# The slots layer's gates and states, row loads, products of zeros and engine orders of a four-layer kernel

**Trace summary.** How to read it: one execution, slowest core, us unless ns; L and a number is a source line. 1 busy time by engine, 2 the same in 40 slices (tenths; PEclk the granted TensorE clock), 3 DMA queues, 4 the chain that set the end, 5 groups by cost and what they waited for, 6 DMA issues and landing times.

```text
span 317.7 us, 5497 instructions; the slowest of 8 cores (313.6 to 317.7 us)
## 1 busy us (share of the span) xinstructions
PE 265.6 (84%) x2014; PEld 148.0 (47%) x2014; DVE 235.9 (74%) x620; ACT 158.7 (50%) x226; POOL 56.3 (18%) x52
## 2 busy tenths in 40 slices
PE   5568799987599999987999967889999999997270
PEld 1235568866254765633664643332433434434250
DVE  4626878689568577785659989897997998655664
ACT  1279773143067156343533165273775768994140
POOL 2760000121501010159940011000000000110211
PEclk9989987599799799997999985997998999999956
DMA  5306520000000000000554000333041000000011
GB/s 121 86 7 119 124 79 3 2 2 3 0 2 0 2 0 1 0 1 2 171 117 110 1 5 0 121 79 74 4 102 38 6 0 4 6 2 0 1 34 33
DMA packets 14471, 11.63 MB, mean 37 GB/s; under 512 B 5086, under 2 KB 12849, under 8 KB 13932
## 3 DMA queue, kind: packets, MB, share of 16 engines
q1 hardware_dynamic: 14444, 11.28, 14.4%
HBM read 8.43 MB, written 2.75 MB: 35 GB/s over the span
## 4 chain that ended last, share of the span: by engine, by line
PE 64%; DVE 20%; ACT 5%; issue 4%; SPq 3%; POOL 1%; DMA 1%; DVEq 0%; POOLq 0%; ACTq 0%
PE psum L666 15%; DVE sa_maxima L1066 8%; PE psum L686 8%; PE psum L1002 8%; PE psum L988 5%; PE psum L972 5%; PE psum L674 2%; SPq L359 2%; ACT sa_probs L930 2%; DVE sa_xn L219 1%; PE psum L1407 1%; PE psum L1339 1%; PE psum L955 1%; PE psum L1347 1%; PE psum L1417 1%
## 5 line engine op out<-in xcount | busy, mean ns | idle before, releaser
L1066 DVE TENSOR_REDUCE sa_maxima<-psum 128x1 f32<-128x512 f32 x128 | 79.4, 679 | 6.7 <-PE psum L972 6.5
L930 ACT ACTIVATE sa_probs<-psum 128x1024 f32<-128x1024 f32 x64 | 62.1, 1026 | 20.1 <-PE psum L988 19.8
L666 PE MATMUL psum<-me_xn_t,weights_up 128*128 128x512 f32 (+1 forms) x104 | 52.6, 638 | 0.7 <-ACT me_xn_t L610 0.7
L988 PE MATMUL psum<-sa_q_rows,sa_k_rows 64*128 64x512 f32 x128 | 31.0, 487 | 9.6 <-DVE sa_maxima L1066 5.0
L1002 PE MATMUL psum<-sa_probs,sa_v_one 128*32 128x512 f32 x256 | 34.0, 640 | 0.1
L622 ACT ACTIVATE me_first<-psum,weights_up_bias 128x512 f32<-128x512 f32 (+1 forms) x26 | 17.6, 685 | 31.5 <-PE psum L666 26.6
L972 PE MATMUL psum<-sa_k_rows,sa_q_rows 62*128 62x512 f32 x128 | 32.9, 472 | 0.5 <-DVE sa_maxima L1066 0.2
L666 PEld LDWEIGHTS psum<-me_xn_t,weights_up 128*128 128x128 f32 (+1 forms) x104 | 18.6, 197 | 19.9 <-issue 15.8
L686 PEld LDWEIGHTS psum<-weights_down,me_hidden 128*128 128x128 f32 (+1 forms) x208 | 25.7, 197 | 4.6 <-issue 3.6
L753 DVE SCALAR_TENSOR_TENSOR me_both<-psum,weights_up_bias,me_first 128x512 f32<-128x512 f32 (+1 forms) x26 | 20.0, 781 | 9.8 <-PE psum L666 4.6
L988 PEld LDWEIGHTS psum<-sa_q_rows,sa_k_rows 64*128 64x128 f32 x128 | 13.3, 192 | 29.4 <-ACT sa_probs L930 10.3
(11 more groups left out here) (248 smaller groups left out, 401.7 us busy)
## 6 DMA issues: line engine op xcount, KB each, us to landing
parts_scratch<-sa_parts SPq DMA_DIRECT2D x4, 512.0 KB, 3.1
sa_q_rows<-parts_scratch SPq DMA_DIRECT2D x16, 128.0 KB
sa_k_rows<-parts_scratch SPq DMA_DIRECT2D x16, 128.0 KB
weights_up<-in_L_ffn_w SPq DMA_DIRECT2D x2, 704.0 KB
weights_down<-in_L_ffn_w SPq DMA_DIRECT2D x1, 704.0 KB
x_res<-in_L_attn_x SPq DMA_DIRECT2D x2, 256.0 KB, 4.3
out<-x_res SPq DMA_DIRECT2D x2, 256.0 KB, 2.3
sa_q_rows<-max_scratch SPq DMA_DIRECT2D x16, 8.0 KB
```

The lines of the kernel that those rows point to most:

```text
L666: pe.matmul(ps[0:size[n], :], up[k][:, n * P:n * P + size[n]], xn_t[:, g % 2, :], start=True, stop=True)\
L930: act.activation(probs[:, unit % UNITS, n % 2 * 2:n % 2 * 2 + 2, n % 4 // 2, :], c.banks.pair_at("s", "b", n, g), ACT.Exp)\
L988: mm = pe.matmul(ps[:, e, :], k_rows[half % SLOTS][rows, pair % HALF_PAIRS, kb * P:(kb + 1) * P], q_rows[half % SLOTS][rows, pair % HALF_P ...
L1066: dve.tensor_reduce(maxima[:, g % 2, column:column + 1], c.banks.at("s", "a", n, g), AX.X, ALU.max)\
```

**Old kernel.**

- time, median of 3: 319.18 us (318.41 to 320.48)
- profiled execution: 319.4 us, span 317.7 us on its slowest core (1)
- cores: 313.6 to 317.7 us, granted clock 0.910 to 0.926
- PE busy: 265.6 us, 84%
- DVE busy: 235.9 us, 74%
- ACT busy: 158.7 us, 50%
- POOL busy: 56.3 us, 18%
- maxima of the attention (L1066, DVE): 79.4 us, 128 of 679 ns
- probabilities (L930, ACT): 62.1 us, 64 of 1026 ns

**Computes.**

```python
# gated slots: 4 heads, K = V = 32, M = 64 slots
q, k, v = swish(x @ Wq), swish(x @ Wk), x @ Wv
f = log_sigmoid(x @ Wf) / 8.0
s = 1.0 - exp(f)
# for each step t
hk = hk * exp(f_t) + k_t (x) s_t
p = softmax((q_t * scale) @ hk)
hv = hv * exp(f_t) + s_t (x) v_t
o_t = p @ hv
# then an RMS norm per head, times g_norm_w, and @ Wo

# softmax attention: 16 heads of 8
attn = softmax(q @ k.T / sqrt(8))
out = attn @ v @ W_out + b_out
```

**Change tried.** The log of the gate, its sign turned, is one Softplus on ScalarE out of PSUM for each pair of tiles (`minus_log`), and the matrices of steps G and D are negated. Step ga is split in two. The states are carried by three scans, (state + add) * decay along the chunks, over 512 elements each (a zero decay between rows ends each run); two ScalarE copies bring the sums of step U from PSUM into their order, and D writes each decay 32 times. The states lie with the chunk as the innermost index, so that steps H and o read them with a stride of 8 elements. Of the four copies of step H two move to VectorE. The upper and the lower part of q and k are stored apart as they are ready, in a layout in which one transfer of 256 KB loads what two of 128 KB did. Steps `fill` are pairs of bfloat16 products of zeros whose result nothing reads: one pair in the first sequence's attention, two in the channel mix. All orders and many banks are new; those of sync, gpsimd and vector, and most of tensor, are left out here.

```diff
@@ ORDERS, cut to the slots layer, the start of the maxima, and the zeros @@
     "scalar": """
-        g0.xt g0.vf0 c0.set g0.vf1 s0.set g0.ln g1.xt g0.q g0.k g0.ga g1.q g0.kt g0.G0 g0.G1 g1.k g1.vf0 g0.D g1.vf1
-        g1.ln g0.H g0.st0 g0.st1 g1.ga g0.eL0 g1.G0 g1.G1 g1.kt g0.eL1 g0.pt0 g1.D g0.pt1 g1.H g1.st0 g0.ont g1.eL0
+        g0.xt g0.vf0 g0.vf1 c0.set g1.xt g0.q g0.k g0.ga0 g0.ga1 g0.D g0.G0 g0.G1 g0.kt g1.vf0 g0.U0 g0.U1 g1.vf1 g0.H
+        g1.q g1.k g1.ga0 g0.st0 g0.st1 g1.G0 g0.eL0 g0.eL1 g1.kt g1.G1 g0.pt0 g1.D g1.ga1 g0.pt1 g1.U0 g1.U1 g1.H
...
     "tensor": """
-        m1.wb9@2 s0.a0@3 s0.a1@0 s0.a2@6 s0.a3@5 s0.a4@4 m1.ua11@7 m1.ua12@3 s0.a5@0 s0.a6@6 s0.a7@7 s0.a8@5 s0.a9@3
-        m1.dn6 m1.ub11@4 s0.a10@0 s0.a11@6 m1.ub12@7 s0.a12@5 s0.a13@3 s0.a14@0 s0.a15@4 m1.wb10@7 m1.wb11@6 m1.dn7
-        m1.dn8 s0.a16@5 s0.a17@3 m1.wb12@0 m1.dn9 s0.a18@2 s0.a19@4 s0.mx0@7 m1.dn10 m1.dn11 m1.dn12 s0.a20@5 s0.a21@6
...
-        c0.k@4 c0.v@3 c0.r@2 c1.xt@2 c1.k@7 c1.r@6 c1.v@7""",
...
+        s0.xt@0 m1.ua6@5 s0.k@7 s0.q@0 m1.wb2@2 m1.wb3@1 m1.wb4@6 m1.dn0@7 m1.dn1 m1.ua7@2 m1.ua8@0 m1.ub8@5 m1.ub9@4
+        m1.ua9@1 m1.dn2 m1.wb5@6 s0.v@0 s0.a0@1 s0.a1@6 s0.a2@2 s0.a3@3 s0.a4@5 m1.ua10@4 m1.ub10@0 s0.a5@1 s0.a6@6
+        s0.a7@4 m1.dn3 m1.dn4 m1.dn5 s0.a8@5 m1.wb6@1 s0.a9@6 s0.a10@2 s0.a11@3 m1.wb7@0 m1.wb8@4 s0.a12@5 m1.ua11@6
...
+        s0.b10@2 s0.a43@0 s0.a44@1 x0.fill0@4 s0.b11@4 s0.b12@6 s0.b13@2 s0.a45@0 s0.a46@4 s0.a47@5 s0.b14@0 s0.a48@6
...
+        c0.r@1 c1.xt@1 x0.fill1@6 x0.fill2@6 c1.k@6 c1.r@7 c1.v@6""",
     "vector": """
-        m1.bo9 s0.v m1.bo10 m1.hi7 m1.hi8 s0.a0 s0.a1 s0.a2 s0.a3 s0.a4 s0.a5 s0.a6 s0.a7 s0.a8 s0.a9 s0.a10 m1.bo11
-        m1.bo12 s0.a11 s0.a12 s0.a13 s0.a14 m1.hi9 s0.a15 m1.hi10 s0.a16 m1.hi11 m1.hi12 s0.a17 s0.mx0 s0.a18 s0.a19
...
+        m1.hi1 m1.bo5 s0.kl m1.hi2 s0.ql m1.bo6 m1.hi3 m1.hi4 m1.bo7 m1.bo8 m1.bo9 m1.hi5 s0.v s0.a0 s0.a1 s0.a2 s0.a3
+        s0.a4 s0.a5 s0.a6 m1.bo10 s0.a7 s0.a8 s0.a9 s0.a10 m1.hi6 m1.hi7 m1.hi8 s0.a11 s0.a12 s0.a13 s0.a14 s0.a15
+        s0.a16 s0.a17 m1.bo11 m1.hi9 s0.a18 s0.a19 s0.a20 s0.a21 s0.a22 s0.a23 s0.mx0 m1.bo12 m1.hi10 m1.hi11 m1.hi12
...
@@ -276,11 +277,18 @@
 
     def vector(dve, name, n, g):
         dve.wait_ge(c.consts, CONSTS)
+        dve.memset(c.nothing[:, :], 0.0).then_inc(c.nothing_set, 1)
         dve.tensor_copy(c.ident_bf[:, :], c.ident[:, :]).then_inc(c.ident_bf_ready, 1)
 
     def tensor(pe, name, n, g):
 
-
+        if name == "fill":
+            unread = c.banks.claim(pe, "x", name, n, g, c.nothing_set, 1)
+            pe.wait_ge(c.nothing_set, 1)
+            zeros = c.nothing[:, :].unsqueeze(1).broadcast_to([P, TILES, P])
+            for _ in range(2):
+                pe.matmul(unread, c.nothing[:, :], zeros, start=True, stop=True)
+            return
         pe.wait_ge(c.ident_bf_ready, 1)
         wide = c.ident_bf[:, :].unsqueeze(1).broadcast_to([P, TILES, P])
@@ -852,24 +860,25 @@
             weights.load(sp, 1)
         if name == "sp":
             for i, part in enumerate(("q", "k")):
-                sp.wait_ge(taken[part], g + 1)
-                sp.dma_start(parts_dram[g, i].rearrange("a c t -> c a t"), parts[:, i, :, :].bitcast(F32)).then_inc(parts_stored, 16)
+                sp.wait_ge((upper, taken)[n][part], g + 1)
+                to = (q_dram[g, :, n].rearrange("e d p t -> e (d p) t"),
+                      k_dram[g, :, :, n].rearrange("e d p t -> (e d) p t"))[i]
+                sp.dma_start(to, parts[:, i, n, :].bitcast(F32)).then_inc(parts_stored, 16)
         if name == "lr":
 
             sp.wait_ge(rows_set, (1, 3, 4)[slot])
-            sp.wait_ge(parts_stored, 32 * (g + 1))
+            sp.wait_ge(parts_stored, 16 * 2 * PARTS * (g + 1))
             if half >= SLOTS:
                 sp.wait_ge(b_filled, B_N // 2 * (half - SLOTS + 1))
-            pairs = slice(n * HALF_PAIRS * SEQ, (n + 1) * HALF_PAIRS * SEQ)
-            q_src, k_src = (parts_dram[g, i].rearrange("a (e d p) t -> e d a (p t)", e=2, d=DH) for i in range(2))
-            of_part = [DH, PARTS, HALF_PAIRS * SEQ]
+            of_half = slice(n * HALF_PAIRS * SEQ, (n + 1) * HALF_PAIRS * SEQ)
             for e in range(2):
-                for a in range(PARTS):
-                    rows = slice(e * PAIR + a * PARTS * DH, e * PAIR + (a + 1) * PARTS * DH)
-                    sp.dma_start(q_rows[slot][rows, :, :].bitcast(F32).rearrange("r p t -> r (p t)"),
-                                 q_src[e, :, a, pairs].unsqueeze(1).broadcast_to(of_part)).then_inc(rows_loaded[slot], 16)
-                    sp.dma_start(k_rows[slot][rows, :, :].bitcast(F32).rearrange("r p t -> r (p t)"),
-                                 k_src[e, :, :, pairs]).then_inc(rows_loaded[slot], 16)
+                rows = slice(e * PAIR, e * PAIR + PRODUCTS)
+                q_src = q_dram[g, e].rearrange("a d p t -> (a d) (p t)")[:, of_half]
+                k_src = k_dram[g, e].rearrange("d b p t -> (d b) (p t)")[:, of_half]
+                sp.dma_start(q_rows[slot][rows, :, :].bitcast(F32).rearrange("r p t -> r (p t)"),
+                             q_src.unsqueeze(1).broadcast_to([PARTS * DH, PARTS, HALF_PAIRS * SEQ])).then_inc(rows_loaded[slot], 16)
+                sp.dma_start(k_rows[slot][rows, :, :].bitcast(F32).rearrange("r p t -> r (p t)"),
+                             k_src.unsqueeze(0).broadcast_to([PARTS, DH * PARTS, HALF_PAIRS * SEQ])).then_inc(rows_loaded[slot], 16)
         if name == "ms":
             quad = QUADS * g + n
             sp.wait_ge(taken["mx"], quad + 1)
@@ -967,7 +976,7 @@
             pair, j, e = n // (2 * TILES), n % (2 * TILES) // 2, n % 2
             half = 2 * g + pair // HALF_PAIRS
             if pair % HALF_PAIRS == 0 and j == 0 and e == 0:
-                pe.wait_ge(rows_loaded[half % SLOTS], 16 * 4 * PARTS * (half // SLOTS + 1))
+                pe.wait_ge(rows_loaded[half % SLOTS], 16 * 2 * PARTS * (half // SLOTS + 1))
             rows = slice(e * PAIR, e * PAIR + ZEROS_END)
             pe.matmul(claim(), q_rows[half % SLOTS][rows, pair % HALF_PAIRS, j * P:(j + 1) * P],
                       k_rows[half % SLOTS][rows, pair % HALF_PAIRS, :], start=True, stop=True).then_inc(filled[name], 1)
@@ -1135,12 +1143,12 @@
         for name, shape in (
             ("q_t", [P, SEQ]), ("k_t", [P, SEQ]), ("kv", [P, TILES, 2, D]),
             ("keep", [P, TILES, SLOTS]), ("write", [P, TILES, SLOTS]), ("write_t", [P, TILES, PAIRS, P]),
-            ("state", [P, CHUNKS - 1, PAIRS, COLS]), ("state_k", [P, CHUNKS - 1, SLOTS])):
+            ("state", [P, PAIRS * HK, CHUNKS]), ("state_v", [P, 2, PAIRS * HK, CHUNKS]), ("state_k", [P, CHUNKS - 1, SLOTS])):
             halves.setdefault(name, []).append(sb(f"{name}{g}", shape))
@@ -1154,12 +1162,11 @@
     xn = sb("xn", [P, TILES, D])
     xn_t = sb("xn_t", [P, SEQ])
     tanh_q, tanh_k = sb("tanh_q", [P, SEQ]), sb("tanh_k", [P, SEQ])
-    abs_z = sb("abs_z", [P, 2, SLOTS])
     gate = sb("gate", [P, TILES, SLOTS])
-    gate_log = sb("gate_log", [P, TILES, SLOTS])
+    minus_log = sb("minus_log", [P, TILES, SLOTS])
     unkeep = sb("unkeep", [P, TILES, SLOTS])
-    decay = sb("decay", [P, PAIRS, CHUNKS - 1])
-    undecayed = sb("undecayed", [P, CHUNKS - 1, PAIRS, 2 * HK])
+    decay = sb("decay", [P, PAIRS, HK, CHUNKS])
+    adds = sb("adds", [P, 2, PAIRS * HK, CHUNKS])
     a_sb = sb("a_sb", [P, PAIRS, 2, TILES, CH])
     logit = sb("logit", [P, 2, BOTH * SLOTS])
     p_keep = sb("p_keep", [P, 2, BOTH * SLOTS])
@@ -1206,13 +1212,14 @@
     def gpsimd(pool, name, n, g):
         link = c.pool.link
         if name == "set":
+            link(pool.memset(decay[:, :, :, CHUNKS - 1:CHUNKS], 0.0))
             link(pool.memset(causal[:, :], 1.0))
             pool.affine_select(out=causal[:, :], in_=causal[:, :], compare_op=ALU.is_ge, fill=0.0, base=0,
                                pattern=[[1, P]], channel_multiplier=-1).then_inc(zeros_ready, 1)
             pool.wait_ge(zeros_ready, 1)
         if name == "own":
 
-            pool.memset(state[n][:, :, :, HK:COLS], 0.0)
+            pool.memset(state_v[n][:, :, :, :], 0.0)
             pool.memset(state_k[n][:, :, :], 0.0).then_inc(zeros_ready, 1)
             pool.wait_ge(zeros_ready, n + 2)
         if name == "ni":
@@ -1256,17 +1263,14 @@
             tiles = slice(2 * n, 2 * n + 2)
             act.wait_ge(filled["vf"], 2 * g + n + 1)
             act.activation(kv[g % 2][:, tiles, 1, :], both[:, :, 0:D], ACT.Copy, scale=-1.0)
-            wait_past(act, exp_z_done, g, 2, n)
-            act.activation(abs_z[:, :, :], both[:, :, D:D + SLOTS], ACT.Abs).then_inc(abs_done, 1)
-            act.wait_ge(abs_done, 2 * g + n + 1)
-            wait_past(act, write_ready, g, 2, 0)
-            act.activation(gate[:, tiles, :], abs_z[:, :, :], ACT.Exp, scale=-1.0).then_inc(exp_z_done, 1)
-        if name == "ln":
-            act.wait_ge(exp_z_done, 2 * g + 2)
```

(142 more changed lines are left out.)

120 lines of the change are left out of this document (62 added, 58 removed).

**Outcome.** Change in run time: +12.9%.

The kernel after took 360.77 us (median of 4, 357.54 to 360.87) against 318.8 us before: a ratio of 1.129, 95% interval 1.122 to 1.137. It is 42 us slower. Times are medians over all executions; the ratios and intervals leave out slow ones, such as one of the kernel before at 329.3 us in which two cores had a granted clock of 0.856. The profiled execution took 357.54 us, with a span of 355.8 us on core 2.

The account below looks back on a forecast made before the run. The slots layer was taken as bound by a ScalarE and VectorE chain up to about 39 us, then by TensorE to 66 us. Sum: 319.2 - 5 (slots) - 2 (attention) - 1 (tail) = 311 us, range 304 to 318.

Parts of the forecast that it names:

- The row loads by 256 KB stand in no large wait of TensorE: 0.: Loads of the q and k rows for the softmax attention: no large TensorE wait depends on them, so 0 us saved.
- The orders: Softmax attention: the new order begins the maxima earlier among the experts, where VectorE has room; 2 us saved.
- The slots layer: First 75 us: scans replace multiply-adds and products, Softplus the logarithm; 2.5, 1 and 1.5 us, together 5 us saved.
- The tail: End of the kernel: products of zeros meet a clock of 0.64 over 5.67 us of work; 1 us saved.
- The other side that I named: Serial scan, strided reads, table loads: slots give 2 us back, attention waits for banks; 323 us; slower by over 1%: 0.11.

**Why the prediction was wrong.**

I forecast 311 us: 5 us saved in the slots layer, 2 us in the attention, 1 us at the tail, and nothing for the transfers. The kernel took 360.8 us against 318.8 us.

**The cause.** Two kinds of transfer in the change run on 2 of the 16 DMA engines: the loads of the k rows, whose outermost dimension is the two copies, and the stores of q, whose outermost dimension is the two halves of the heads. TensorE waited 45.3 us in all for rows and for a small store of maxima queued behind them, where it had waited 1.7 us before. With both kinds split into transfers over all engines, the changed kernel took 325.8 us. With their sizes and numbers kept and a dimension of 16 put outermost (each q load had to be split in two for it), it took 326.2 us. With the old transfers put back it took 327.6 us. The old kernel with nothing but the new transfers took 356.5 us against 319.9 in a single execution. Four of its cores had a low clock from before the rows moved; the other four took 343 to 346 us where they had taken 315 to 318, so 25 to 30 us are shown to be the transfers'.

The Trainium skill, "DMA: Bandwidth & Descriptors", section "Why a DMA increments its semaphore by 16 and not by 1", states that the number of engines is the largest up to 16 that divides the slowest dimension of both patterns. The traces agree: 2 outermost went with a DMA share of 0.12 to 0.15, 8 with 0.51 to 0.53, 16 with 0.92.

**The step that failed: "The row loads by 256 KB stand in no large wait of TensorE: 0."** In place of 0 the new transfers cost 35 us: with the k loads spread over more engines the kernel took 344.7 us, and with the q stores spread too it took 325.8. I took the old kernel's list of waits, where the loads had none, as the price of the new ones, which were other transfers; the stores, changed as well, had no term at all. The diff showed it: the k source had gone from `[DH, PARTS, ...]`, 8 outermost, to `k_src.unsqueeze(0)`, 2 copies outermost. The old trace had the price beside it: the loads with 8 outermost ran at half of the DMA engines and 112 to 117 GB/s. In proportion (an estimate) two engines make 28 GB/s and need 37 us for the 1 MB of k rows of one sequence; measured were 49 to 55 GB/s, some 20 us. The first score needs only the first of three row buffers, half of that. In the old kernel 7.7 us lay between the issue of that buffer's last load at 159.6 us and the first score at 167.3 us; in the new one the same load landed 14.1 us after its issue.

**Why 20 us of slow transfers cost 42.** It happened twice. For the first sequence the rows themselves were late: the q stores took until 158.0 us from an issue at 143.4 us, then the k loads until 174.05 us, and the attention's first scores stood still for 20.9 us. For the second sequence the victim was another: one queue serves all, and the store of the third quarter's maxima, 16 KB, landed 13.3 us after its issue instead of the usual 1.4, behind the k loads. The maxima had been ready at 228.9 us and their store was issued only at 237.9 us, since the queue itself waited for the second sequence's stores and then issued its loads. TensorE stood for 21.7 us. VectorE and ScalarE idled with it, so nothing was made up. The clock came on top: between 158 and 176 us and between 242 and 252 us the granted clock was 0.50, its lower level of 1.2 GHz, after TensorE had stood still, and the next products, of 64x512, took 0.80 us for a pair instead of 0.49.

**The orders: 2 us expected.** The waits of TensorE for VectorE's maxima, 5.0 us, did go, while those for ScalarE's probabilities grew from 2.3 to 4.9 us. And the new order asks for the first rows at 153.2 us instead of 167.3, and leaves less work between a quarter's maxima and their use: from the product that turns the third quarter's maxima to the first that reads them 7.6 us passed in the old kernel (1.7 of them a wait) and 4.9 us in the new one with the maxima's store moved ahead of the row loads (0.8 of them a wait). So even with all DMA engines at work TensorE waited 6.4 us for rows and 6.7 us for maxima. With their store moved ahead of the second sequence's loads that wait was 0.8 us, the rows came 4.1 us late, and the time was 323.1 us, still 0.9% above the old kernel (interval 0.1 to 1.7). With the old transfers put back, all the rest of the change together cost 7.7 us. The term of 2 us was thus not seen in any run; that the earlier start's own waits for rows and maxima took it fits these waits and is not shown by itself.

**The slots layer: 5 us expected.** I gave the first sequence's chain 2.5 us by the scans and 1 us by the logarithm, and the second sequence 1.5 us more. Over the eight cores the product that transposes the first states began at 37.23 us before and at 34.95 us after in the mean: 2.3 us of the 3.5 came. But the experts' first large product began at 80.7 us before and at 79.7 us after in the mean: only 1.0 us reached them. Between the two TensorE got a new wait, 3.4 us on each core where it had been 0.5, for a product of the second sequence's softmax on VectorE (`gs_p_keep`). On core 2 two of that sequence's scans and the first sequence's norm ran on VectorE among the steps that this product needs; which of them cost the time was not tested. The wait of 3.1 us for the experts' normalised input, which the old kernel had, went. The scans are mis-sized too: I gave 2.0 us as their least and summed with it, and they took 3.65 us, 1.21 to 1.23 us each. The Trainium skill, "DVE: opcode table, instruction layouts, handler registers and perf-mode slots", section "6. Datapath and trigger behaviour", states that the scan runs at half throughput; the trace agrees, as a product of 512 elements took 0.69 us. The copies that bring the sums into order (0.59 us each on ScalarE) had been counted at 0.6 us. The load of a table did stay, as I had counted: five loads of 1.28 us in the layer before, five after.

**The tail: 1 us expected.** On core 5, from 300 to 316 us, the clock was 0.71 with the zeros (in the run with the maxima moved) and 0.61 before. What that gave was not measured by itself.

**The other side that I named**, 323 us by the scan and the banks, had the scan's rate right and the cause wrong: the slots gave 1.0 us and not -2, and the waits that made the loss were for transfers. What stays open: whether the slots layer and the orders are worth anything once rows and maxima come in time, since every run with mended transfers still waited 10 to 18 us for them; and why four cores of the old kernel with new transfers had a clock of 0.82 already among the experts.

**What to carry to other kernels.**

When a diff merges transfers, write down the outermost dimension of source and target of each, before and after: a zero-step copy or a pair of halves put first confined the transfer to as many engines here. A list of waits prices only the transfers that were in it; give new ones a price of their own, and look what small store waits in the same queue. A hole in TensorE's slices over a DMA digit of 1 was the sign here: few engines, long busy.

**What the runs showed of the hardware that was not expected.**

The rate did not follow the number of engines: the row loads moved 49 to 55 GB/s on 2 engines, 112 to 117 on 8 and 155 on 16 (share 0.92), so each engine moved 26, 14 and 10 GB/s. An engine moved more where fewer were at work, and going from 8 to 16 gave only a third more.
